# Second attention of a two-layer decoder: q and k made transposed for four sequences, values in column strips, scores one sequence ahead; semaphores cleared one layer later

### Which function is being tuned?

```python
def _L1_attn_ref(X, Wq, bq, Wk, bk, Wv, bv, Wo, bo):
    N_HEADS = 16
    B, S, D = X.shape
    ...
    scale = jnp.asarray(1.0 / np.sqrt(np.sqrt(d_head)), X.dtype)
    Q = (X @ Wq.T + bq).reshape(B, S, H, d_head) * scale
    K = (X @ Wk.T + bk).reshape(B, S, H, d_head) * scale
    V = (X @ Wv.T + bv).reshape(B, S, H, d_head)
    scores = jnp.einsum('bqhd,bkhd->bhqk', Q, K)
    causal = jnp.tril(jnp.ones((S, S), bool))
    scores = jnp.where(causal[None, None], scores, -jnp.inf)
    attn = jax.nn.softmax(scores.astype(jnp.float32), axis=-1).astype(X.dtype)
    out = jnp.einsum('bhqk,bkhd->bqhd', attn, V).reshape(B, S, D)
    return out @ Wo.T + bo
...
x = x + _L0_attn_ref(_layernorm(x, axis=-1), ...)
x = x + _L0_xattn_ref(_layernorm(x, axis=-1), ctx_2048, ...)
x = x + _L0_ffn_ref(_layernorm(x, axis=-1), ...)
x = x + _L1_attn_ref(_layernorm(x, axis=-1), ...)
x = x + _L1_xattn_ref(_layernorm(x, axis=-1), mask_BxSx4224_bf0, ctx_2048, ctx_2048, ...)
x = x + _L1_ffn_ref(_layernorm(x, axis=-1), ...)
```

### What was edited?

The second attention gets a function of its own. q and k are made for four sequences at once with the weights as the stationary operand and 448 columns of normalised input moving, so they come out transposed; eight such units make one group of four sequences, two in each step, and the first ten run ahead of the loop. Bias and scale go into the copies of ScalarE. The scores of the next sequence are issued between the transposes of this sequence's probabilities, into a second buffer. The exponential takes the negated maximum as its bias and sums as it goes, 16 instructions to a sequence; GpSimd divides the probabilities. The values stand as weights of 32 columns, each head in a strip of 32 output partitions, so that the result comes out transposed; the bias of v goes through the output projection once and is added to x on GpSimd. The low and high parts of the transposed input share their place with the next layer's weight buffer, whose loads therefore wait for the last v. Semaphores of a part are no longer cleared in a block of their own but by GpSimd inside a later part.

```diff
-    def recycle_semaphores(self, others=()):
-        with self.nc.Block() as block:
-            @block.gpsimd
-            def _(pool):
-                for handle in self.sems + list(others):
-                    pool.sem_clear(handle)
-        self.sem_ctx.close()
+    def next_stage(self, others=()):
+        self.past.append((self.sem_ctx, self.sems + list(others)))
+        for stage in self.cleared:
+            stage.close()
+        self.cleared = []
+        self.sem_ctx = self.all_sems.enter_context(ExitStack())
         self.sems = []
+    def clear_past_semaphores(self, pool):
+        for stage, handles in self.past:
+            for handle in handles:
+                pool.sem_clear(handle)
+            self.cleared.append(stage)
+        self.past = []
...
+def grouped_attention(k, x, w, zT, mask, bias_cols, bias_o, stream, ahead):
     nc, ps = k.nc, k.ps
+    T, GROUP = S, 4
+    wq, wk, wv, wo = w
...
+        z = sb("z", [T, 2, D])
+        qT = sb("qT", [P, 2, DC, GROUP * T])
+        kT = sb("kT", [P, 2, DC, GROUP * T])
+        v = sb("v", [T, GROUP, D])
+        prob = sb("prob", [T, 2, 4, 4, T])
+        probT = sb("probT", [T, 4, 4, T])
+        neg_max = sb("neg_max", [T, 4, 4])
+        total = sb("total", [T, 4, 4])
+        inverse = sb("inverse", [T, 4, 4])
+        oT = [sb(f"oT{i}", [P, DC, T], F32R) for i in range(2)]
+        stats = sb("next_stats", [T, 2, 6])
+        ve = sb("next_ve", [T, B])
         block = ctx.enter_context(nc.Block())
         def tiled(bank):
             return ps[bank][:, 0:4 * T].rearrange("p (c t) -> p c t", t=T)
...
+            def project_unit(n):
+                g, part, m = n // 8, (wq, wk)[n % 8 // 4], n % 4
+                pe.wait_ge(s["z_low"], GROUP * (g + 1))
+                wait(pe, s["unit_taken"], n - 1)
                 for c in range(DC):
+                    mm = product(pe, ps[unit_bank(n)][:, 0:GROUP * T], [h[:, c, m * P:m * P + P] for h in part],
+                                 [h[:, g % 2, c, :] for h in zT], c == 0, c == DC - 1)
+                mm.then_inc(s["unit_in_psum"], 1)
+            def project_v(b):
+                pe.wait_ge(s["z_low"], b + 1)
+                wait(pe, s["v_taken"], b - 1)
                 for c in range(DC):
+                    mm = product(pe, ps[v_bank(b)][0:T, :], [h[:, b // GROUP % 2, c, of_batch(b)] for h in zT],
+                                 [h[:, c, :] for h in wv], c == 0, c == DC - 1)
                 mm.then_inc(s["v_in_psum"], 1)
+            def scores(t):
+                pe.wait_ge(s["unit_taken"], 8 * (t // GROUP + 1))
                 wait(pe, s["scores_masked"], 4 * t)
                 for c in range(4):
                     for r in range(4):
                         rows = slice(32 * r, 32 * r + 32)
+                        mm = pe.matmul(tiled(r)[0:T, c, :], qT[rows, t // GROUP % 2, c, of_batch(t)],
+                                       kT[rows, t // GROUP % 2, c, of_batch(t)], start=True, stop=True)
                 mm.then_inc(s["scores_in_psum"], 1)
+            def transpose_probs(t, rows):
+                for r in rows:
+                    pe.wait_ge(s["probs_ready"], 4 * t + r + 1)
+                    if r == 0:
+                        pe.wait_ge(s["z_low"], min(t + 2 * GROUP + 1, B))
+                    elif r == 1:
+                        pe.wait_ge(s["unit_taken"], min(2 * t + 10, 32))
+                    else:
+                        pe.wait_ge(s["probsT_ready"], 4 * t + r - 1)
+                    for c in range(4):
+                        mm = pe.transpose(tiled(5 - r % 2)[0:T, c, :], prob[:, t % 2, r, c, :], k.ident[0:T, 0:T])
+                    mm.then_inc(s["probsT_in_psum"], 1)
+            def weigh_values(t):
+                pe.wait_ge(s["probsT_ready"], 4 * t + 4)
+                pe.wait_ge(s["v_taken"], min(t + GROUP, B))
+                for c in range(4):
+                    for r in range(4):
+                        h = 4 * c + r
+                        mm = pe.matmul(tiled(7)[32 * r:32 * r + 32, c, :], v[:, t % GROUP, 32 * h:32 * h + 32],
+                                       probT[:, r, c, :], start=True, stop=True)
+                mm.then_inc(s["outT_in_psum"], 1)
+            def project_out(t):
+                pe.wait_ge(s["out_low"], t + 2)
+                pe.wait_ge(s["unit_taken"], min(2 * t + 11, 32))
+                wait(pe, s["x_done"], t)
+                for c in range(DC):
+                    mm = product(pe, ps[6][0:T, :], [h[:, c, :] for h in oT], [h[:, c, :] for h in wo],
+                                 c == 0, c == DC - 1)
+                mm.then_inc(s["y_in_psum"], 1)
+            for b in range(GROUP):
+                transpose_z(b)
+            for n in range(10):
+                project_unit(n)
+                if 1 <= n < 1 + GROUP:
+                    transpose_z(GROUP + n - 1)
+                if n == 8:
+                    scores(0)
+            pe.wait_ge(s["unit_taken"], 10)
+            for b in range(GROUP):
+                project_v(b)
+            transpose_z(2 * GROUP)
+            pe.wait_ge(s["v_taken"], GROUP - 1)
+            project_out(-1)
+            for t in range(B):
+                transpose_probs(t, (0, 1))
+                if t + 1 < B:
+                    scores(t + 1)
+                transpose_probs(t, (2, 3))
+                if 11 + 2 * t < 32:
+                    wait(pe, s["x_done"], t)
+                    pe.wait_ge(s["bias_ready"], 1)
+                    project_unit(10 + 2 * t)
+                weigh_values(t)
+                if 11 + 2 * t < 32:
+                    project_unit(11 + 2 * t)
+                if t + GROUP < B:
+                    pe.wait_ge(s["out_low"], t + 2)
+                    project_v(t + GROUP)
+                if t + 2 * GROUP + 1 < B:
+                    transpose_z(t + 2 * GROUP + 1)
+                project_out(t)
+            def take_unit(n):
+                act.wait_ge(s["unit_in_psum"], n + 1)
+                g, m = n // 8, n % 4
+                out, col, by = ((qT, m, scale), (kT, DC + m, 1.0))[n % 8 // 4]
+                act.activation(out[:, g % 2, m, :], ps[unit_bank(n)][:, 0:GROUP * T], ACT.Identity, scale=by,
+                               bias=bias_cols[:, col:col + 1]).then_inc(s["unit_taken"], 1)
+            def take_v(b):
+                act.wait_ge(s["v_in_psum"], b + 1)
+                act.activation(v[:, b % GROUP, :], ps[v_bank(b)][0:T, :], ACT.Copy).then_inc(s["v_taken"], 1)
+            def exponential(t, r):
+                act.wait_ge(s["minus_max"], 4 * t + r + 1)
+                for c in range(4):
+                    op = act.activation(prob[:, t % 2, r, c, :], prob[:, t % 2, r, c, :], ACT.Exp,
+                                        bias=neg_max[:, r, c:c + 1], accum_out=total[:, r, c:c + 1])
+                op.then_inc(s["exp_done"], 1)
...
+            for b in range(GROUP):
+                z_high(b)
+            act.wait_ge(s["cols_scaled"], 1)
+            for n in range(10):
+                take_unit(n)
+                if 1 <= n < 1 + GROUP:
+                    z_high(GROUP + n - 1)
+            for r in range(4):
+                exponential(0, r)
+                take_v(r)
+            z_high(2 * GROUP)
+            for t in range(B):
                 for r in range(4):
+                    take_probsT(t, r)
+                if t + 1 < B:
+                    exponential(t + 1, 0)
+                if 11 + 2 * t < 32:
+                    take_unit(10 + 2 * t)
+                if t + 1 < B:
+                    exponential(t + 1, 1)
+                out_high(t)
+                if t + 1 < B:
+                    exponential(t + 1, 2)
+                    exponential(t + 1, 3)
+                if 11 + 2 * t < 32:
+                    take_unit(11 + 2 * t)
+                if t + GROUP < B:
+                    take_v(t + GROUP)
+                if t + 2 * GROUP + 1 < B:
+                    z_high(t + 2 * GROUP + 1)
...
+            def tops(t):
+                dve.wait_ge(s["scores_in_psum"], t + 1)
+                wait(dve, s["probsT_in_psum"], 4 * (t - 1))
+                for r in range(4):
+                    dve.tensor_tensor(prob[:, t % 2, r], tiled(r)[0:T], mask[:, None, :].to_broadcast([T, 4, T]),
+                                      ALU.add).then_inc(s["scores_masked"], 1)
+                    dve.wait_ge(s["scores_masked"], 4 * t + r + 1)
+                    dve.tensor_reduce(neg_max[:, r], prob[:, t % 2, r], AX.X, ALU.max, negate=True)\
+                        .then_inc(s["minus_max"], 1)
+            def invert(t, r):
+                dve.wait_ge(s["exp_done"], 4 * t + r + 2)
+                wait(dve, s["probs_ready"], 4 * t)
+                dve.reciprocal(inverse[:, r:r + 2], total[:, r:r + 2]).then_inc(s["inverse_ready"], 1)
...
+            tops(0)
+            invert(0, 0)
+            invert(0, 2)
+            z_low(2 * GROUP)
```

(178 more changed lines are left out.)

189 lines of the change are left out of this document (41 added, 148 removed).

### What does the profiler show before the change?

The page is one execution under the profiler, slowest core; times in us unless marked ns, Lnnn a source line. Parts: engine busy times, 40 slices in busy tenths (PEclk is TensorE's granted clock), DMA queues, the critical chain, the costliest instruction groups (busy, mean ns, idle before and its releaser), DMA issues. The chain is left out here.

```text
span 3858.1 us, 54530 instructions
## 1 busy us (share of the span) xinstructions
PE 3487.9 (90%) x18143; PEld 2763.3 (72%) x18156; DVE 2468.2 (64%) x6488; ACT 1638.3 (42%) x3694; POOL 937.9 (24%) x981
## 2 busy tenths in 40 slices
PE   6884999997899999899999969999499979997999
PEld 4553787785778787677778748888377756666887
DVE  4888888886576767667676667997556532227433
ACT  4554445443434343543434326884243323331222
POOL 2654444443322222422222221003212100000000
PEclk9886999998999999999999979999699989998999
DMA  5113001002000001100000058997300023333000
GB/s 210 20 19 75 1 0 66 0 0 85 19 27 19 26 19 48 62 20 26 19 26 19 8 187 309 402 397 273 130 1 1 1 89 106 112 106 106 10 10 20
DMA packets 114511, 296.88 MB, mean 77 GB/s; under 512 B 38112, under 2 KB 42208, under 8 KB 109104
## 3 DMA queue, kind: packets, MB, share of 16 engines
q1 hardware_dynamic: 107952, 276.46, 20.5%
q0 software_dynamic: 6400, 18.36, 1.6%
HBM read 252.57 MB, written 42.21 MB: 76 GB/s over the span
## 5 line engine op out<-in xcount | busy, mean ns | idle before, releaser
L40 PE MATMUL bank<-w,cross_ctx_part 128*125 128x512 f32 x1536 | 517.4, 418 | 8.1 <-DVE cross_qn L1089 4.7
L40 PEld LDWEIGHTS bank<-w,cross_ctx_part 128*125 128x125 f32 x1536 | 281.9, 187 | 93.6 <-DVE cross_kn L1089 14.5
L40 PE MATMUL bank<-w_low,cross_ctx_part 128*125 128x512 f32 x768 | 303.8, 396 | 0.0
L999 ACT ACTIVATE cross_prob<-bank,cross_neg_max 112x375 f32<-112x375 f32 x256 | 147.0, 574 | 359.0 <-DVE cross_neg_max L1095 359.0
L40 PE MATMUL bank<-moe_wt,moe_zT 128*128 128x448 f32 x1176 | 265.1, 374 | 2.1 <-DVE moe_zT L1661 1.5
L1095 DVE TENSOR_REDUCE cross_neg_max<-bank 112x1 f32<-112x375 f32 x256 | 134.1, 524 | 198.1 <-PE bank L871 195.5
L1656 DVE TENSOR_TENSOR moe_wt<-moe_raw,moe_wt 128x1792 fp32r<-128x1792 f32 (+1 forms) x111 | 232.5, 2109 | 18.0 <-ACT moe_wt L1563 16.3
L40 PE MATMUL bank<-w,self_xq 128*112 128x512 f32 x512 | 214.5, 419 | 24.1 <-DVE w_low L596 24.1
L40 PEld LDWEIGHTS bank<-moe_wt,moe_zT 128*128 128x128 f32 x1176 | 215.4, 190 | 18.1 <-issue 1.7
L40 PE MATMUL bank<-mlp_zT,mlp_signs 128*128 128x448 f32 x1024 | 221.1, 369 | 4.7 <-DVE mlp_zT L2270 4.7
L1563 ACT ACTIVATE moe_wt<-moe_raw 128x1792 fp32r<-128x1792 f32 (+1 forms) x111 | 196.8, 1775 | 40.3 <-DMA moe_raw<-in_moe_w 30.9
(11 more groups left out here) (397 smaller groups left out, 8369.7 us busy)
## 6 DMA issues: line engine op xcount, KB each, us to landing
moe_raw<-in_moe_w SPq DMA_DIRECT2D x74, 896.0 KB, 8.0
moe_raw<-in_moe_w SPq DMA_DIRECT2D x37, 1024.0 KB, 8.9
stream<-in_L1f SPq DMA_DIRECT2D x32, 768.0 KB, 4.3
cross_ctx_raw<-in_ctxT SPq DMA_DIRECT2D x32, 750.0 KB, 4.1
wide_ctxT<-in_ctxT SPq DMA_DIRECT2D x16, 750.0 KB, 12.7
wide_ctx_rows<-in_ctx SPq DMA_DIRECT2D x16, 750.0 KB
expert_rows<-a_zeros SPq DMA_DIRECT2D x1, 8960.0 KB, 27.2
moe_zrow<-expert_rows SPq DMA_DIRECT2D x35, 256.0 KB, 7.9
```

Source lines behind the costliest of these rows:

```text
L40: mm = pe.matmul(out, a, b, start=first and n == 0, stop=last and n == len(pairs) - 1)
L999: op = act.activation(prob[:, t % SLOTS, i, :], score_bank(t)[0:S, i * NK:(i + 1) * NK], ACT.Exp, bias=neg_max[:, h:h + 1], accum_out=tota ...
```

### How fast was the old version?

| quantity | value |
|---|---|
| median of 3 runs | 3876.39 us (3875.65 to 3877.39) |
| profiled execution, own time | 3859.84 us |
| its span | 3858.1 us |
| mean granted TensorE clock | 0.951 |
| TensorE busy | 3487.9 us, 90% |
| VectorE, ScalarE, GpSimd busy | 64%, 42%, 24% |
| second attention, first to last compute instruction | 2751.7 to 3119.6 us of the span |

### What happened to the run time?

Faster: a run takes 3.1% less time than it did.

The kernel after takes 3754.68 us (median of 4 runs, 3750.95 to 3759.21), the kernel before, run beside it, 3876.02 us; the ratio is 0.9693, 95% interval 0.9677 to 0.9708.

A forecast was written before the change was run, and what follows sets the result against it. TensorE was taken to bound the second attention: 4.8 us off each sequence, 77 us over 16, less 14 us for start and end, plus 15 us from semaphores: 3876 - 63 - 15 = 3798 us, range 3766 to 3832.

The forecast's parts named there:

- Less weighing time: Second attention, weighing the values: 3.44 us now, about 2.3 us as 16 x 112 columns in column strips, 1.1 us less per sequence.
- The lower clock was assumed to stay: Second attention: the values' 4.41 us, against 3.04 us for as many products of q, show a lower clock, assumed to stay.
- A step of 17 us: Second attention, one sequence: 4.8 us off the 21.6 us leaves a step of about 17 us, 77 us over 16 sequences.
- Scores one sequence ahead, 1 us of waits a step: Second attention: scores issued one sequence ahead take another 1 us of waits off each sequence.
- Taking away three sets of transposes, and q and k as 448-column products: Second attention, per sequence: three sets of transposes removed, 1.8 us less; q and k made transposed for four sequences, 0.9 us less.
- The longer start and end: Second attention: ten projection groups and four values before first probabilities are transposed, last five steps wait for softmax; 14 us lost.
- Semaphores: Clearing between parts, 312 x 44 ns, 13.7 us with every engine held; moved beside other work, with its barriers, gives 15 us.
- The softmax chain left uncovered, a step of 24 us: Rival, second attention: the chain from scores to transposes is not covered, step 24 us, kernel 3899 us; no separate chance given.

### Why the prediction had the right direction and too small a gain

The kernel became 121 us faster, 3876 to 3755 us, where 78 us and at least 44 us had been forecast and 3766 us was the low end. **The main cause is that TensorE, which bounds the second attention before and after, has less to do in each sequence, never waits in a full step, and keeps its full clock**: a step fell from 21.56 us (clock 0.94) to 14.46 us (clock 1.00). With 16 steps that is 114 us; a longer start and end give back 21 us, and the attention's own work fell from 367.9 to 274.9 us, 93 us. The clearing of semaphores adds 22 us: with only that put back the kernel took 3777.1 us. That makes 115 us. The last 6 us are not placed; the kernel before alone spread from 3864 to 3880 us.

| term | forecast, us | measured, us |
|---|---|---|
| transposes of q, k and output, per step | 1.8 | 1.1 |
| q and k as 448-column products, per step | 0.9 | 0.7 |
| weighing the values, per step | 1.1 | 2.2 |
| waits and transposed probabilities, per step | 1.0 | 1.5 |
| clock, per step | 0 | 1.2 |
| start and end of the attention, in all | +14 | +21 |
| semaphores, in all | 15 | 22 |

The measured terms are differences from the start of one row to the start of the next, at full clock, with what the slow steps took beyond 20.34 us as the clock; they and 0.3 us of small changes give 7.1 us. The weighing, the order of the scores and the semaphores were also put back one by one; the transposes and the 448-column products were not, their 1.1 and 0.7 us stand on the rows of the two traces alone.

- **Less weighing time: the mechanism was right, its price failed.** The prediction put 16 strips of 112 columns at 2.3 us, from a row of the first layer's strips that took 2.67 us for 2048 columns. That row was read at half clock: the window around it has a granted clock of 0.50, which is the level of 1.2 GHz.

  ```profile
  106.50:112.40 5.90, 5.76 (x20) 2.81 (x22) 3.32 (x7) 1.20 (x3) 1.98 (x3) 0.50 0.37 69
  ```

  Eleven of the 14 rows of that kind took 2.67 us, all at 0.50, so a look at a second one would not have shown it. Two stand at full clock, and the first of them took 1.80 us, 1.73 us up to the next row:

  ```profile
  89.47 1.80 PE L2585 MATMUL bank<-a_probT,a_kv 128*32 128x512 f32 x8
  ...
  89.47:91.20 1.73, 1.73 (x9) 0.29 (x8) 0.00 (x0) 0.60 (x1) 0.00 (x0) 1.00 0.00 1
  ```

  By that row the strips would cost about 1.5 us (an estimate: 1.73 us times 1792 / 2048 columns). In the new loop, at the full 2.4 GHz, they take 0.90 us against 3.08 us of the old form, so the gain is 2.18 us and not 1.1 us (the 3.44 us that the prediction had for the old form came from a slow step). Of the 1.4 us by which the price was too high, the clock of the row is 0.8 us; the other 0.6 us is that these strips are cheaper for each column than the first layer's, 0.50 ns against 0.84 ns; why is not shown. Putting the old form back into the new kernel cost 36 us in the attention, 6 us of it by a lower clock in the full steps. The page TensorEngine Tiling (Array Packing) of the Trainium skill, section Performance Considerations, puts a stationary operand 32 wide at 4× column tiling. This trace's ratio of 3.4 is no test of that factor, as the change also exchanged which operand moves.
- **The lower clock was assumed to stay: this step failed.** The prediction took the slow v row (4.41 us) as a fixture and put the clock at nothing. In the kernel before eight of 15 steps took 19.9 to 20.4 us, and the others were slow around the weighing and v; that is 18 us in all, 1.2 us a step. In the new loop v takes 2.8 us up to the next row, at a clock of 1.00. The cause was looked for in two ways, and neither stands alone. With column strips alone in the old kernel the clock still fell (0.93), behind waits of 0.89, 0.29 and 0.73 us. With the longest wait alone removed it fell more (0.88), and the kernel was 0.3% slower. With both it stayed at 1.00, with 12 steps in a row alike. And with the old weighing put back into the new kernel it fell to 0.96 over 168 us in which TensorE never waited. So the old weighing was enough without waits, and in the old kernel the stretch ahead of the strips was enough without the old weighing; why one step of a kernel is slow and the next quick is not settled. The page TensorE: Matmul & The Clock Gate of the Trainium skill, section "A second HAM failure mode: psum-queue depth-cycling", has short idle times between groups of matmuls switch the clock; the run with the strips alone agrees (0.93, with 1.91 us of waits a step), and the 168 us without idle time at 0.96 show a fall that this does not explain.
- **A step of 17 us** was the sum of the terms and so was 2.5 us too long. Over 16 sequences the 4.8 us taken off became 7.1 us, 37 us more, which is most of the miss of 43 us; the clock (1.2 us a step) and the weighing (1.1 us a step) are the two terms that make it.
- **Scores one sequence ahead, 1 us of waits a step: the size held, in part by luck.** Issued at the start of their own step, in the new kernel, they cost 1.07 us in a full step, and 23.6 us in the attention with the last steps, without lowering the clock (0.99; a single run). But the waits that went in the loop of before, 0.89 and 0.29 us, were for copies of k and of transposed probabilities, not for the scores or the softmax; the longer of them went because k comes out of its product transposed and is no longer copied twice.
- **Taking away three sets of transposes, and q and k as 448-column products: right in kind, 0.9 us too high together.** A row's duration overlaps the next one: four transposes last 0.60 us, but the next row starts 0.37 us after them.
- **The longer start and end: right in kind.** Ten units and four values before the loop take the first transposed probabilities to 51 us after the start, and in the last steps v waits 3.07 us for the low part of the output and then takes 5.46 us at half clock: 21 us more than before, not 14 us.
- **Semaphores: mechanism right, 15 us too few.** The clears were counted, 13.7 us, and little for entering and leaving six blocks; with the six blocks put back the kernel took 22.4 us longer.
- **The softmax chain left uncovered, a step of 24 us,** was the strongest other way, and it did not come: TensorE was busy for all of the 159 us of the 11 full steps.

### What carries over to other kernels?

Before a row from another part of the kernel is taken as a price, look at the granted clock of its window: a row at half clock hid 0.8 us a step of the gain here, and its other shape 0.6 us. Where several narrow products can stand in column strips, price them by rows of that kind and shape at full clock, or say that the price is a bound. Where TensorE is the bound, look at several steps: if some are slow and some quick, look whether their clock differs, as it did here. That difference is part of what can be won, and taking away one of its causes may gain nothing until the other is gone too.

### What did the runs show of the hardware?

- Removing a wait made the kernel slower: with k transposed earlier TensorE waited 0.55 us less in a step (0.34 and 0.29 us instead of 0.89 and 0.29 us), the clock of the loop fell from 0.94 to 0.88, and the whole took 0.29% (0.15 to 0.42%) longer.
- Two changes that gain 23 us and lose 10 us alone gained 46 us in the attention together, because only together do they leave the clock at 1.00.
- With the old weighing in the new kernel the clock was 0.96 over 168 us in which TensorE was busy throughout; with the weighing in strips it was 1.00 over 159 us, busy throughout as well.
- Waits of 0.34 and 0.64 us in each step left the clock at 0.99 where the weighing stood in strips and the rest of the step was wide matmuls.
